# AdaLN block with attention and mixture of experts: expert blocks of 512 rows with stationary weights

### What is the reference?

```python
mod = (_silu(L0_c) @ L0_wmod).reshape(L0_c.shape[0], 6, 1, -1)
sa, ca, ga, sb, cb, gb = (mod[:, 0], mod[:, 1], mod[:, 2], mod[:, 3], mod[:, 4], mod[:, 5])
...
h = _layernorm(x, axis=-1) * (1 + ca) + sa
x = x + ga * _L0_attn_ref(h, L0_attn_Wq, L0_attn_Wk, L0_attn_Wv)
h = _layernorm(x, axis=-1) * (1 + cb) + sb
x = x + gb * _L0_ffn_ref(h, ...)

# _L0_ffn_ref
logits = jnp.einsum('bsd,de->bse', x, gate_w)
top_vals, top_idx = jax.lax.top_k(logits, K)
gate_scores = jax.nn.softmax(top_vals, axis=-1)
...
h = jax.nn.silu(jnp.einsum('bsd,edh->ebsh', x, w1) + b1) * (jnp.einsum('bsd,edh->ebsh', x, w2) + b2)
expert_out = jnp.einsum('ebsh,ehd->ebsd', h, w3) + b3
return jnp.einsum('ebsd,bse->bsd', expert_out, w_dense)
```

### What was edited?

- An expert block has 512 rows instead of 128, so there are 33 + 13 = 46 blocks. The ring of loaded blocks has 4 places instead of 6, and GpSimd scatters a block's result with four instructions.
- The weights are the stationary operand of the up products, and the 512 rows move. The hidden rows come out transposed already, so their second transpose and its copy go away, and b1 and b2 are added by ScalarE's silu and VectorE's gating, not by products.
- ScalarE copies each block's weights to a fixed place (w12_cur with 1024 columns, w3b_cur with 260), and TensorE reads no register.
- A row has 130 floats (input, score, token number) instead of 257. gb is multiplied in at the final sum, which VectorE does in three operations for each sequence.
- The final sum of a sequence comes after each block from the 36th on, and its load is queued behind the row load of a block.

```diff
 GROUPS = ((0, 13), (13, 16))
-BLOCKS = [((last - first) * S * 2 + E * (P - 1)) // P for first, last in GROUPS]
-CAPS = [(last - first) * S + P for first, last in GROUPS]
+BLK = 512
+BT = BLK // P
+BLOCKS = [((last - first) * S * 2 + E * (BLK - 1)) // BLK for first, last in GROUPS]
+CAPS = [(last - first) * S + BLK for first, last in GROUPS]
 BASES = [sum(E * cap for cap in CAPS[:g]) for g in range(len(GROUPS))]
 SPARE = sum(E * cap for cap in CAPS)
-WIDE = 2 * D + 1
+WIDE = D + 2
+AT_W, AT_TOKEN = D, D + 1
 IDLE_TOKEN = 2 * NB * S
 IDLE = 16
-RING = 6
+IDLE_STEP = 2 * 2 * TT
+RING = 4
+W3B = HC * D + 2 * HC
 TWO_ONES = 0x3F803F80
...
+        rows_dram = dram("rows_dram", [SPARE + IDLE * BLK, WIDE])
+        y2_dram = dram("y2_dram", [IDLE_TOKEN + IDLE * BLK, D])
 
...
-        ht_first = [sb(f"ht_first{i}", [P, P], F32R) for i in range(2)]
-        ht_rest = [sb(f"ht_rest{i}", [P, P], F32R) for i in range(2)]
...
+        ht_first = [sb(f"ht_first{i}", [P, BLK], F32R) for i in range(2)]
+        ht_rest = [sb(f"ht_rest{i}", [P, BLK], F32R) for i in range(2)]
+        hidden = [probs[:, HC * i:HC * i + HC] for i in range(2)]
+        gate_act = [probs[:, 4 + i] for i in range(2)]
+        y_rows = [sb(f"y_rows{i}", [P, BT, D]) for i in range(RING)]
         y2_in = sb("y2_in", [P, 2, TT, 2, D])
         x2_in = sb("x2_in", [P, 2, TT, D])
-        half_out = sb("half_out", [P, 2, TT, D])
+        gb_in = sb("gb_in", [P, 2, D])
+        y_sum = probs[:, 6].rearrange("p (t c) -> p t c", t=TT)
+        y_gated = probs[:, 7].rearrange("p (t c) -> p t c", t=TT)
         y_out = sb("y_out", [P, 2, TT, D])
 
         bank = [ctx.enter_context(nc.psum_tensor(f"bank{i}", [P, S], F32)) for i in range(8)]
...
+        up_gate = (bank[0], bank[2])
+        up_value = (bank[1], bank[3])
+        y_bank = bank[4]
+        ht_bank = bank[5]
 
 
...
+            def idle_fill(k):
+
+                sp.wait_ge(s_idle_row, k + 2)
+                first = SPARE + IDLE_STEP * P * k
+                sp.dma_start(rows_dram[first:first + IDLE_STEP * P].rearrange("(p j) c -> p (j c)", p=P),
+                             rows[:].rearrange("p f k t c -> p (f k t c)")).then_inc(s_idle_filled, DMA)
 
             def idle_store(g):
 
                 sp.wait_ge(s_table, TABLE * (g + 1))
                 for e in range(E):
-                    at = sp.value_load(idle_at[g][0:1, e:e + 1], min_val=0, max_val=SPARE + (IDLE * len(GROUPS) - 1) * P)
-                    idle = SPARE + (IDLE * g + e) * P
-                    sp.dma_start(rows_dram[bass.ds(at, P)], rows_dram[idle:idle + P]).then_inc(s_idle, DMA)
+                    at = sp.value_load(idle_at[g][0:1, e:e + 1], min_val=0, max_val=SPARE)
+                    idle = SPARE + e * BLK
+                    sp.dma_start(rows_dram[bass.ds(at, BLK)], rows_dram[idle:idle + BLK]).then_inc(s_idle, DMA)
...
             def row_load(n):
 
                 g, i = block_at_n(n)
                 if i == 0:
                     group_ready(g)
-                at = sp.value_load(block_at[g][0:1, i:i + 1], min_val=0, max_val=SPARE + (IDLE * len(GROUPS) - 1) * P)
+                at = sp.value_load(block_at[g][0:1, i:i + 1], min_val=0, max_val=SPARE + (IDLE - 1) * BLK)
+                e = sp.value_load(block_e[g][0:1, i:i + 1], min_val=0, max_val=E - 1)
                 if n >= RING:
-                    sp.wait_ge(s_y_scattered[n % RING], n // RING * DMA)
-                sp.dma_start(row_in[n % RING][:], rows_dram[bass.ds(at, P)]).then_inc(s_row_in[n % RING], DMA)
+                    sp.wait_ge(s_y_scattered[n % RING], n // RING * BT * DMA)
+                sp.dma_start(row_in[n % RING][:].rearrange("p t c -> p (t c)"),
+                             rows_dram[bass.ds(at, BLK)].rearrange("(p t) c -> p (t c)", t=BT))\
+                    .then_inc(s_row_in[n % RING], DMA)
+                sp.dma_start(b3_in[n % RING][:], b3_dram[bass.ds(e, 1)].rearrange("o i c -> (o i) c"))\
+                    .then_inc(s_row_in[n % RING], DMA)
 
             def result_load(b):
 
                 g = group_of(b)
+                if b >= 2:
+                    sp.wait_ge(s_fin, b - 1)
+                sp.dma_start(x2_in[:, b % 2], x2_dram[b].rearrange("(t p) c -> p t c", p=P))\
+                    .then_inc(s_y2_in[b % 2], DMA)
+                sp.dma_start(gb_in[:, b % 2], mod_dram[b:b + 1, 2 * D:3 * D].broadcast_to([P, D]))\
+                    .then_inc(s_y2_in[b % 2], DMA)
                 if b == GROUPS[g][0]:
                     for i in range(RING):
-                        sp.wait_ge(s_y_scattered[i], scatters_before(sum(BLOCKS[:g + 1]), i) * DMA)
-                if b >= 2:
-                    sp.wait_ge(s_fin, b - 1)
+                        sp.wait_ge(s_y_scattered[i], scatters_before(sum(BLOCKS[:g + 1]), i) * BT * DMA)
                 sp.dma_start(y2_in[:, b % 2].rearrange("p t k c -> p t (k c)"),
...
-                    42: lambda: idle_store(1),
+                    1: lambda: (inv_store(NB - 1, 1), inv_load(NB - 1, 1), x2_store(NB - 2), x_back_load(NB - 1)),
+                    17: lambda: (x2_store(NB - 1), mod_load(NB - 1)), 28: lambda: idle_store(1),
...
-                    if b < GROUPS[0][1]:
-                        result_load(b)
-                    if 1 <= b <= GROUPS[0][1]:
-                        f_store(b - 1)
+                b = n - BLOCKS[0] - RING + 1
+                if 0 <= b < GROUPS[0][1]:
+                    result_load(b)
+                    if b >= 2:
+                        f_store(b - 2)
 
             for n in range(N_BLOCKS):
-                if n >= RING:
-                    piece(n - RING)
                 row_load(n)
-            for n in range(N_BLOCKS - RING, BLOCKS[0] + 2 * GROUPS[0][1] + RING + 2):
-                piece(n)
-            for b in range(*GROUPS[1]):
+                piece(n - RING + 1)
+            late = N_BLOCKS - RING + 1 - BLOCKS[0] - RING + 1
+            for b in range(late, NB):
                 result_load(b)
-                if b > GROUPS[1][0]:
-                    f_store(b - 1)
...
                 for k in range(2):
-                    pool.iota(rows[:, par, k, :, 2 * D].bitcast(I32), [[2 * P, TT]], base=2 * S * f + k,
+                    pool.iota(rows[:, par, k, :, AT_TOKEN].bitcast(I32), [[2 * P, TT]], base=2 * S * f + k,
                               channel_multiplier=2).then_inc(s_token, 1)
+
...
+            def idle_rows(k):
+
+                pool.wait_ge(s_idle_row, 1)
+                if k:
+                    pool.wait_ge(s_idle_filled, k * DMA)
+                pool.iota(rows[:].rearrange("p f k t c -> p (f k t) c")[:, :, AT_TOKEN].bitcast(I32), [[1, IDLE_STEP]],
+                          base=IDLE_TOKEN + IDLE_STEP * P * k, channel_multiplier=IDLE_STEP).then_inc(s_idle_row, 1)
...
-                                   score[:].unsqueeze(3).broadcast_to([P, 2, TT, D]), ALU.mult).then_inc(s_g_row, 1)
+                pool.tensor_copy(rows[:, par, :, :, AT_W], score[:]).then_inc(s_w_col, 1)
                 pool.wait_ge(s_slot, f + 1)
-                pool.wait_ge(s_g_row, f + 1)
+                pool.wait_ge(s_w_col, f + 1)
...
             def scatter_y(n):
 
                 pool.wait_ge(s_y_row, n + 1)
-                pool.indirect_dma_start(y2_dram,
-                                        bass.IndirectOffsetOnAxis(ap=row_in[n % RING][:, 2 * D:2 * D + 1].bitcast(U32),
-                                                                  axis=0),
-                                        y_rows[n % RING][:], None).then_inc(s_y_scattered[n % RING], DMA)
+                for t in range(BT):
+                    pool.indirect_dma_start(y2_dram,
+                                            bass.IndirectOffsetOnAxis(
+                                                ap=row_in[n % RING][:, t, AT_TOKEN:AT_TOKEN + 1].bitcast(U32), axis=0),
+                                            y_rows[n % RING][:, t], None).then_inc(s_y_scattered[n % RING], DMA)
...
                     steps[n]()
+                b = n - BLOCKS[0] - 2
+                if 0 <= b < GROUPS[0][1]:
+                    finish(b)
 
             def rest(n):
                 dve.wait_ge(s_ht_first, n + 1)
                 if n >= 2:
-                    dve.wait_ge(s_up, n - 1)
-                dve.tensor_tensor(ht_rest[n % 2][:], ht_bank[n % 2][:, 0:P], ht_first[n % 2][:].bitcast(F32),
-                                  ALU.subtract).then_inc(s_ht_rest, 1)
-
...
-            def gate(n):
-                dve.wait_ge(s_act, n + 1)
+                    dve.wait_ge(s_up, HC * (n - 1))
+                dve.tensor_tensor(ht_rest[n % 2][:], ht_bank[:], ht_first[n % 2][:].bitcast(F32), ALU.subtract)\
+                    .then_inc(s_ht_rest, 1)
+
+            def gate(n, c):
+                u = HC * n + c
+                dve.wait_ge(s_act, u + 1)
                 if n >= 2:
-                    dve.wait_ge(s_hid_turn, n - 1)
```

(227 more changed lines are left out.)

144 lines of the change are left out of this document (57 added, 87 removed).

### What does the profiler show before the change?

One profiled execution on the slowest core, in us unless ns is written; L12 is line 12 of the kernel. 1 busy time (PEld: TensorE's weight loads), 2 busy tenths in 40 slices (PEclk: granted clock), 3 DMA queues, 4 the chain that ended last, 5 costly groups with the idle time before them and its releaser, 6 DMA issues.

```text
span 1812.5 us, 23653 instructions
## 1 busy us (share of the span) xinstructions
PE 1419.7 (78%) x6495; PEld 544.6 (30%) x6495; DVE 917.2 (51%) x2277; ACT 822.5 (45%) x1733; POOL 713.7 (39%) x980
## 2 busy tenths in 40 slices
PE   2787788888888888888786788888888888875442
PEld 1121122222222222222121354544444444433221
DVE  4686778888888888888793122221111111111011
ACT  2076677776767767786676222222222222211110
POOL 4221355655556455665535326241111111122223
PEclk8598888997999888898899555555555555555555
DMA  6348555656546555565613212122111111122325
GB/s 147 70 89 173 98 118 126 135 135 140 104 121 138 134 108 118 130 142 132 127 57 112 75 40 71 42 63 63 40 40 40 40 40 40 40 72 89 94 73 154
DMA packets 404153, 170.64 MB, mean 94 GB/s; under 512 B 293667, under 2 KB 379859, under 8 KB 400699
## 3 DMA queue, kind: packets, MB, share of 16 engines
q1 hardware_dynamic: 380859, 125.39, 32.4%
q0 software_dynamic: 10688, 26.17, 4.4%
q10 hardware_dynamic: 12480, 17.57, 3.1%
HBM read 91.17 MB, written 79.20 MB: 94 GB/s over the span
## 4 chain that ended last, share of the span: by engine, by line
PE 53%; DVE 14%; issue 8%; DMA 7%; POOL 7%; ACT 5%; SPq 4%; ACTq 1%; DVEq 0%; POOLq 0%
PE bank L1549 9%; PE bank L1635 8%; DVE neg_max L1001 7%; PE bank L1522 7%; PE bank L1610 6%; PE bank L1625 5%; PE bank L1616 4%; PE bank L1536 3%; PE bank L1614 3%; PE bank L1612 3%; ACT probs L1342 3%; DVE hidden L1242 3%; DMA mod_all<-mod_dram 2%; DMA row_in<-rows_dram 1%; DMA o_dram<-o_sb 1%
## 5 line engine op out<-in xcount | busy, mean ns | idle before, releaser
L1001 DVE TENSOR_REDUCE neg_max<-bank 128x1 f32<-128x512 f32 x1024 | 639.9, 682 | 145.7 <-PE bank L1522 143.8
L1342 ACT ACTIVATE probs<-bank 128x512 f32<-128x512 f32 x1024 | 547.0, 601 | 231.0 <-PE bank L1536 215.7
L1522 PE MATMUL bank<-Kt,Qt 48*128 48x512 bf16 x1024 | 366.0, 429 | 113.6 <-DVE neg_max L1001 56.9
L1536 PE MATMUL bank<-Qt,Kt 51*128 51x512 bf16 x1024 | 353.2, 419 | 27.0 <-ACT probs L1342 26.8
L905 POOL DMA_INDIRECT y_dram<-y_rows,row_in x142 | 137.7, 970 | 571.8 <-DVE y_rows L1249 569.5
L1249 DVE TENSOR_TENSOR y_rows<-bank,row_in 128x128 f32<-128x128 f32 x142 | 41.4, 292 | 557.9 <-PE bank L1635 557.9
L1549 PE MATMUL bank<-probs,Vt 128*16 128x512 f32 x2048 | 302.6, 666 | 0.1
L1522 PEld LDWEIGHTS bank<-Kt,Qt 48*128 48x128 bf16 x1024 | 72.5, 96 | 474.1 <-DVE neg_max L1001 379.4
L1429 ACT ACTIVATE gate_act<-bank 128x256 f32<-128x256 f32 x142 | 54.5, 384 | 273.5 <-PE bank L1616 273.5
L1635 PE MATMUL bank<-w_sb,hidden_t 128*128 x568 | 173.5, 461 | 0.0
L1635 PEld LDWEIGHTS bank<-w_sb,hidden_t 128*128 128x128 f32 x568 | 131.7, 322 | 72.6 <-issue 72.3
(11 more groups left out here) (189 smaller groups left out, 1435.4 us busy)
## 6 DMA issues: line engine op xcount, KB each, us to landing
row_in<-rows_dram SPq DMA_DIRECT2D x142, 128.5 KB, 2.1
o_dram<-o_sb ACTq DMA_DIRECT2D x64, 256.0 KB, 4.4
y_in<-y_dram SPq DMA_DIRECT2D x16, 512.0 KB, 4.3
q_dram<-q_parts SPq DMA_DIRECT2D x48, 128.0 KB, 5.0
k_dram<-k_parts SPq DMA_DIRECT2D x48, 128.0 KB, 12.3
Qt<-q_dram SPq DMA_DIRECT2D x32, 192.0 KB
Kt<-k_dram SPq DMA_DIRECT2D x32, 192.0 KB
rows_dram<-idle_rows SPq DMA_DIRECT2D x1, 4112.0 KB, 18.9
```

What stands on the lines that cost most here:

```text
L1001: dve.tensor_reduce(neg_max[:, side, a, col:col + 1], score_a[m % 3][:], AX_X, ALU.max, negate=True).then_inc(s_max, 1)
L1342: act.activation(probs[:, 4 * (j % 2) + (k ^ 1)], score_b[n % 3][:], ACT.Exp).then_inc(s_exp, 1)
L1522: pe.matmul(score_a[m % 3][:], Qt[b % BUFS][first:first + ROWS, n, P * c:P * c + P], Kt[b % BUFS][first:first + ROWS, n], start=True, stop ...
L1536: pe.matmul(score_b[m % 3][:], Kt[b % BUFS][first:first + ROWS + PARTS, n, P * c:P * c + P], Qt[b % BUFS][first:first + ROWS + PARTS, n], ...
```

### What were the times without the change?

| what | value |
|---|---|
| median of 3 runs | 1827.58 us (1826.44 to 1832.07) |
| profiled execution, its own time | 1814.27 us |
| span of the profile | 1812.5 us, granted clock 0.704 |
| busy: PE, DVE, ACT, POOL | 78%, 51%, 45%, 39% |
| blocks of 128 rows | 142 |
| load of one sequence's expert results, 512 KB | 4.3 us to landing |

### What did the forecast say?

TensorE was taken to bound the experts; 990 + 15 start + 262 for 35 blocks + 10 table + 119 for seven sequences + 30 + 30 = 1456, plus 14 for median over profile: 1470 us, range 1395 to 1635.

### Did it help?

The kernel now needs 15.3% less time.

The changed kernel took 1550.49 us (median of 4 runs, 1543.48 to 1556.06) against 1829.82 us: a ratio of 0.847, 95% interval [0.842, 0.852]. That is 279 us less, inside the predicted range and 80 us above the predicted time.

What follows compares the result with a forecast made beforehand.

Steps and rivals of the forecast that it cites:

- TensorE bounds the experts before, at 1.2 GHz, and the change cuts its work: Expert part: TensorE busy 87% at 1.2 GHz, 5.0 us per 128 rows; new block 11.5 us where four old take 20.
- The clock rises for part of the time: Expert blocks: TensorE works without the earlier waits, so its clock rises part of the time; 5.8 us a block at 2.4 GHz.
- A block takes 7.5 us as a mixture of clocks, and GpSimd's scatters at 3.9 us lie below it: Expert blocks: 35 x 7.5 = 262 us at mixed clocks; four scatters need 4 x 0.975 = 3.9 us, below that.
- the second group's table: Expert part: 10 us added to the sum for the second group's table.
- Seven blocks in locked step at 17 us: Blocks also finishing a sequence: result load waits behind row load and scatter; about 17 us each, 7 x 17 = 119 us.
- Start, and the end: Expert part: begins at 990 us plus 15 to start; 4 x 7.5 = 30 us, then 30 for the last five sequences.
- the upper bound: Whole kernel: top of the predicted range, 1635 us, beside about 1640 us for all at 1.2 GHz.
- the sum for all blocks at 1.2 GHz: Whole kernel if everything in the sum runs at 1.2 GHz: about 1640 us.
- that for 2.4 GHz: Whole kernel if everything in the sum runs at 2.4 GHz: about 1410 us.
- 46 blocks in locked step at 18 us: Strongest way to slower: all 46 blocks step through scatter, load and gating at 18 us or more, 1850 us; slower 0.02.

### Why was the prediction right, and where its sum was off?

Main cause of the 279 us: the expert part. From the first weighted block to the last it took 767 us before and 498 us after, in the profiled executions. Before, its 142 blocks of 128 rows took 5.0 us each, apart from nine late ones of about 12; after, its 46 blocks of 512 rows took 9.9 us on average over the first 35 intervals, where four old blocks took 20.0, and 18.8 us over the next seven. Two things shortened a block. The clock: the old blocks ran at a granted clock of 0.50, and with three added products in each they ran at 1.00 and the old kernel took 1672.8 us instead of 1819.9, 147 us less. The form of the block together with its length: at a clock of 1.00, 512 rows take 14.2 us in the old form (with the added products) and 6.65 in the new one. The undisturbed time of the expert part, per 512 rows:

| kernel | us for 512 rows | granted clock |
|---|---|---|
| before, 128 rows | 4 x 5.0 = 20.0 | 0.50 |
| before, three products more in a block | 4 x 3.55 = 14.2 | 1.00 |
| changed, 128 rows, ring of six | 4 x 4.63 = 18.5 | 0.50 |
| the same, three products more in a block | 4 x 3.36 = 13.4 | 1.00 |
| changed, 256 rows, ring of six | 2 x 3.52 = 7.0 | 1.00 |
| changed, 512 rows, ring of six | 6.65 | 1.00 |
| changed as given, 512 rows, ring of four | 9.5 | 0.86 |

The new form at the old size gains only 1.5 us of 20, but not because the dropped work was cheap: in the old block the second transposes, the wait ahead of them and the bias product of the up matrices take 1.79 of 5.0 us. At 128 rows the new form pays for it elsewhere, as its twelve up products of 128 columns take 2.72 us where the old three of 512 columns take 1.57. From 256 rows on it does not: at the full clock a product of 128 columns follows the one before by 0.11 us, one of 256 by 0.12 and one of 512 by 0.23, which for the up products of 512 rows makes about 5.3, 2.8 and 2.8 us (an estimate: 48, 24 and 12 of them). And from 256 rows on the clock is at 1.00 without added work. Why it is, where the 128-row blocks stay at 0.50 with TensorE 94% busy, stays open.

Point by point:

- *TensorE bounds the experts before, at 1.2 GHz, and the change cuts its work.* Right. The block at 1.2 GHz was put at 11.5 us and the one at 2.4 GHz at 5.8; with six places in the ring it took 6.65 at a clock of 1.00. The four down groups are most of the difference: they start 0.80 us apart, 3.2 us in all, and not half of the 1.26 us that they take at 1.2 GHz.
- *The clock rises for part of the time.* Right: 0.50 before, 0.86 in the first part of the experts after. Adding three products to each block took it from 0.50 to 1.00, in the old kernel and in the new form with 128 rows. The Trainium skill, TensorE: Matmul & The Clock Gate, section "What's actually happening", says that "the default state is throttled, and activity releases the throttle"; these two pairs of runs agree.
- *A block takes 7.5 us as a mixture of clocks, and GpSimd's scatters at 3.9 us lie below it.* This is the step that failed: the 35 intervals ahead of the late blocks took 347.9 us, 9.9 each, against 272 in the sum (35 x 7.5 and 10 for the second group's table), 76 of the 98 us by which the span exceeded the predicted one. The scatters were priced as a throughput, and what counts is their latency. (They start 1.27 us apart, so even as a throughput four take 5.1 us and not 3.9.) With four places, the row load of block n waits for the scatters of block n - 4, and its rows are wanted at block n - 2. From the weighting to the load it is 7.2 us (0.97 to start, three steps of 1.27, the last scatter and its landing), then 2.7 us to TensorE. TensorE paused for 2.67 us in every second block and fell to 1.2 GHz behind the pause, so that two blocks took about 19 us instead of 13.3. With six places in the ring, for rows, results and b3, and nothing else changed, the undisturbed block fell to 6.65 us, the 35 intervals to 290.7 us and the kernel to 1407 us. So 57 of the 76 us are the ring. The other 19 are waits that six places do not take away, 58 us above TensorE's own 35 x 6.65: in that kernel the longest are 16.7 us for the second group's first rows (the sum had 10), 10.7 us for ScalarE's copy of the weights, and 10.4 and 7.1 us for GpSimd's rows of the routing.
- *Seven blocks in locked step at 17 us.* The mechanism was right; it took 18.8 us, 131.5 against 119. The result load was 5.1 us and not 4.3. The load of the results stood behind a row load that waited for the same block's scatters; with the two loads exchanged, the seven took 9.7 us each and the kernel 1489 us.
- *Start, and the end.* The first block was weighted at 1026.8 us, where the sum had 990 and 15 to start, 1005. In this execution attention kept TensorE until 1000.9 us; in executions of the kernel with six places and of the one with the loads exchanged, whose attention is the same, it was 990.4 and 994.6. Then come 11.1 us until the first rows are there, of which the SyncE queue spends 5.1 us issuing eight loads of the last sequence's attention results ahead of them, and 14.8 us for the first block: 26 us and not 15. ScalarE's copies of the weights are done by then. The last three blocks gave 11.6 us back. The tail after the last block was 29.3 us, predicted 30.

The time lies inside the range, though a wait in every second block was not in the sum. That is partly luck: the upper bound was worked out for blocks that all run at 1.2 GHz (11.5 us), and the pauses of the ring, together with the slow clock behind them, happened to cost less than that. Redone with its own terms, the sum for all blocks at 1.2 GHz gives about 1627 us and not 1640, that for 2.4 GHz about 1404 and not 1410, and 46 blocks in locked step at 18 us about 1877 and not 1850; none of it changes the judgement.

From the start of a block's last scatter, of 64 KB, to its landing the chain of waits shows 2.24 us. The Trainium skill, DMA: Bandwidth & Descriptors, section "Anatomy of one DMA — SWDGE (gpsimd) path", fits 2.0 us plus bytes / 436e3, which makes 2.15 us here, an estimate; the trace agrees.

Not tried: products that take the expert's weights by a register, without ScalarE's copy; what the copy costs or saves is therefore open. The row format (130 floats, gb at the end) was not run alone either, nor was the load of b3 taken out of the round of the ring.

### What carries over to other kernels?

A ring must cover the whole round trip, from the result back to the place that it frees: count it in blocks at the place where the next load is used, not where it is consumed last. Here four places were too few and six were enough, in the same queue order, and a pause cost twice, once as 2.67 us of waiting and once as twelve products at 0.43 us instead of 0.23 behind it. Before calling dropped work worthless because a variant gained little, look at what the variant took back: here short products ate most of what the dropped transposes had given. A load that is needed soon must not stand in a queue behind one that waits for the work that it is meant to release.

### What did the runs show of the hardware?

TensorE showed as busy 87% (before) and 94% (128-row blocks) and still had the clock of 0.50 over hundreds of microseconds; three added products per block doubled it, and more work took less time (5.0 to 3.55 us, 4.63 to 3.36 us). A single pause of 2.67 us was followed by 12 products at 1.2 GHz (0.43 us apart) and down groups at full speed again (0.80 us apart). An fp32r product with its own weights followed the one before hardly sooner with 128 columns than with 256: by 0.11 and 0.12 us at the full clock, and 128 columns by 0.21 at half. Going from 1.2 to 2.4 GHz shortened a product of 512 fp32r columns from 0.43 to 0.23 us, but a down group only from 1.26 to 0.80 us.
